# The end of the qkv stage: diagonal products for the last value block, a new order of the last key taps, and norms inside the stage

## The diff under test

The last value block's 3x3 convolution on the last unit is made wholly by 18 diagonal products, on TensorE in the attention stage, and ScalarE moves the two banks out there. From slot 24 of the last unit VectorE's taps go block by block instead of two blocks interleaved, so that the last key block's transposes come in slot 33 instead of 35. The second value block has five of its eight taps at the end of the stage and three at the start of the projection stage. The norms are summed in the last slot; their reciprocal, their spreading by products and the row scalings stand in the qkv stage, between the first and the last Gram products of the last unit. The stores of the last two value blocks are issued in later stages and waited for there. Two buffers of the projection stage change their place, and a small part of its padding moves from GpSimd to VectorE.

```diff
 # stage_qkv, VectorE
+                    if at(t, UNITS - 1) and s >= TURN_AT:          # TURN_AT = 24
+                        for n in range(2):
+                            if s == SLOTS - 1 and n == 0:
+                                dve.wait_ge(sq_done, UNITS * QK)
+                                V.tensor_reduce(tot[:, 0, :], nrm[:, :, :], AX.X, ALU.add).then_inc(fin, 1)
+                            tap(t, par, *IN_TURN[2 * (s - TURN_AT) + n])
...
             run(dve, step)
+            u, par = UNITS - 1, (UNITS - 1) % 2
+            dve.wait_ge(root_done, 1)
+            V.tensor_scalar(tot[:, 1, :], tot[:, 1, :], 1e-12, None, ALU.max).then_inc(fin, 1)
+            tap(u, par, QO - 2, 1)
+            dve.wait_ge(fin, 2)
+            V.reciprocal(inv_norm[:, :], tot[:, 1, :]).then_inc(fin, 1)
+            for k in range(2, EARLY_TAPS + 1):                     # EARLY_TAPS = 5
+                tap(u, par, QO - 2, k)
+            bridge.rest = range(EARLY_TAPS + 1, ROUND + 1)
+            dve.wait_ge(qnorm, 1)
+            V.tensor_tensor(rows[:, 0], bridge.norms[0:PAIR, 0, 0:NPAIR], tq[:, :], ALU.mult).then_inc(rows_made, 1)
+            dve.wait_ge(halves, 3)
+            dve.wait_ge(rows_made, 1)
+            for s in range(2):
+                V.tensor_scalar(rows[:, 1 + s], rows[:, 0], bridge.half[:, s:s + 1], None, ALU.mult)
 # stage_qkv, ScalarE
-            act.wait_ge(upper_done, 1)
-            nc.scalar.activation(dw[:, ring((UNITS - 1) % 2, QO - 1), 0:UPPER * PW], qbank[0][:, 0, 0:UPPER * PW],
-                                 ACT.Identity, bias=bd[:, QO - 1:QO]).then_inc(upper_out, 1)
             act.wait_ge(fin, 1)
             nc.scalar.activation(tot[:, 1, :], tot[:, 0, :], ACT.Sqrt).then_inc(root_done, 1)
+            first_tap(UNITS - 1, (UNITS - 1) % 2, QO - 1)
+            act.wait_ge(knorm, 1)
+            nc.scalar.activation(bridge.colk, bridge.norms[0:PAIR, 1, 0:C], ACT.Copy)
 # stage_qkv, TensorE
-                        if s % JPO == 3 and s >= 15:
+                        if at(t, UNITS - 1) and s == LAST_TURN:        # LAST_TURN = 33
+                            transposes(t, par, QK - 1)
+                        elif s % JPO == 3 and s >= 15 and not (at(t, UNITS - 1) and s > LAST_TURN):
                             transposes(t, par, (s - 15) // JPO)
...
+            grams(UNITS - 1, 0, LAST_GRAM)                             # LAST_GRAM = 4
+            pe.wait_ge(fin, 3)
...                                  # the norms' 12 + 12 products, as they stood in the attention stage
+            grams(UNITS - 1, LAST_GRAM, NPX + 1)
 # stage_qkv, DMA queue of SyncE
-                sp.wait_ge(v_out[i], 16 * UNITS)
+                sp.wait_ge(v_out[i], 16 * (UNITS - 1))
 # stage_attention, TensorE
-            for n, (h, b, shift) in enumerate(OVERLAP):
...                                  # the norms' products leave
+            for k, (r, n) in enumerate(PARTS):                         # rows 0-4 and 5-8 of the unit
+                for q in range(bridge.TAPS):
+                    y, x = q // KS, q % KS
+                    ins = nc.tensor.matmul(ubank[k][:, 0:n * PW].rearrange("p (y x) -> p y x", y=n), bridge.diag[:, q],
+                                           bridge.pool[:, r + y:r + y + n, x:x + PW], start=q == 0, stop=q == bridge.TAPS - 1)
+                ins.then_inc(products_done, 1)
             pe.wait_ge(wide_ready, 2)
 # stage_attention, ScalarE
-            act.wait_ge(knorm, 1)
-            nc.scalar.activation(colk[:, :, :].rearrange("p h n -> p (h n)"), kbank[0:PAIR, 0:C],
-                                 ACT.Copy).then_inc(knorm_out, 1)
...
+            for k, (y, n) in enumerate(PARTS):
+                act.wait_ge(products_done, k + 1)
+                nc.scalar.activation(bridge.dw[:, slot, y * PW:(y + n) * PW], ubank[k][:, 0:n * PW],
+                                     ACT.Identity, bias=bridge.bd[:, QO - 1:QO]).then_inc(products_out, 1)
 # stage_attention, VectorE
-            dve.wait_ge(qnorm, 1)
-            n = mark(V.tensor_tensor(rows[:, 0], qbank[0:PAIR, 0:NPAIR], tq[:, :], ALU.mult))
-            dve.wait_ge(halves, 3)
-            after(n)
-            mark(V.tensor_scalar(rows[:, 1], rows[:, 0], half[:, 0:1], None, ALU.mult))
-            n = mark(V.tensor_scalar(rows[:, 2], rows[:, 0], half[:, 1:2], None, ALU.mult))
-            dve.wait_ge(knorm_out, 1)
             m = mark(V.tensor_tensor(full[:, :, :], gram[0:PAIR, 0:C].rearrange("p (h n) -> p h n", h=NPAIR),
-                                     colk[:, :, :], ALU.mult))
+                                     colk, ALU.mult))
 # stage_project, VectorE
-            dve.wait_ge(zeroed, 3)
+            for k in bridge.rest:                                      # taps 6, 7, 8 of the second value block
...
+                nc.vector.scalar_tensor_tensor(acc, bridge.all_pools[:, o, y:y + bridge.LR, x:x + PW], bridge.wd[:, o, k:k + 1], acc,
+                                               ALU.mult, ALU.add).then_inc(bridge.taps_done, 1)
+            start.last_padding(nc.vector)
+            dve.wait_ge(zeroed, 5)
 # stage_project, DMA queue of SyncE
+            sp.wait_ge(bridge.taps_done, bridge.taps)
+            sp.dma_start(v_dram...[:, i, first:first + n], bridge.dw[:, slot, 0:n]).then_inc(bridge.v_out[i], 16)
...
+                if at(t, 1):
+                    for i in range(CB):
+                        sp.wait_ge(bridge.v_out[i], 16 * bridge.units)
```

More of the change, by code:

```diff
@@ L383, in qkv_start, with stage_qkv @@
     return start
-def stage_qkv(nc, start, whi, wlo, base, cols, member, ident, kern, inv_norm, v_dram, toep_dram, edge_dram, gram):
+OVERLAP = [(h, b, h * PAIR - b * P) for h in range(NPAIR) for b in range(CB)
+           if h * PAIR < (b + 1) * P and (h + 1) * PAIR > b * P]
+def stage_qkv(nc, start, bridge, whi, wlo, base, cols, member, ident, kern, inv_norm, v_dram, toep_dram, edge_dram, gram,
+              place, tq):
     HALF = 2
@@ L401, in stage_qkv @@
     UX = UR * PW
+    BEGIN = 6
     JPO = UR // 2
@@ L438, in stage_qkv @@
         tot = sb("tot", [P, 2, QK])
-        qbank = [ps(f"qb{i}", [P, 2, 512]) for i in range(NQB)]
+        qbank = [bridge.norms] + [ps(f"qb{i}", [P, 2, 512]) for i in range(1, NQB)]
         tbank = [ps(f"tb{i}", [P, 512]) for i in range(NTB)]
@@ L444, in stage_qkv @@
         averages = tbank[0]
+        bridge.dw = dw
+        bridge.colk = dw[0:PAIR, 0, 0:C]
+        bridge.rows = dw[0:PAIR, 1, 0:3 * NPAIR].rearrange("p (s h) -> p s h", s=3)
+        bridge.taps = UNITS * ALL - ROUND
         second = dw[:, :, :].rearrange("p r n -> p (r n)")[:, 0:CB * CHUNK].rearrange("p (b n) -> p b n", b=CB)
@@ L479, in by_products @@
             return at(u, UNITS - 1) and o == QO - 1
+        TURN_AT = 24
+        IN_TURN = [(o, k) for o in range(QO - 1) for k in range(1, ROUND + 1) if BEGIN + JPO * o + k - 1 >= TURN_AT]
+        TURN_TAP = 2 * (TURN_AT - 9) + 2
+        EARLY_TAPS = 5
         def ring(par, o):
@@ L488, in tap_index @@
                 return k - 1
-            if at(u, UNITS - 1) and o == QO - 1 and k > ROUND // 2:
-                return u * ALL + ROUND * o + k - 1
+            if at(u, UNITS - 1) and (o, k) in IN_TURN:
+                return u * ALL + TURN_TAP + IN_TURN.index((o, k))
             return u * ALL + ROUND * o + 2 * k - (6 if k > ROUND // 2 else 5)
@@ L550, in store @@
                     u, up = t - 1, 1 - par
+                    if at(u, UNITS - 1) and i == 1:
+                        return
                     address(sp, u * UX)
                     wait_taps(sp, u, QK + i)
-                    if by_products(u, QK + i):
-                        sp.wait_ge(upper_out, 1)
                     n = columns_of(u)
@@ L634, in first_tap @@
                                      ACT.Identity, bias=bq[:, o:o + 1], scale=UNSCALE).then_inc(bias_done, 1)
-                before, last = (u, o - RING) if o >= RING else (u - 1, o + QO - RING)
+                if by_products(u, o):
+                    return
+                before, old = (u, o - RING) if o >= RING else (u - 1, o + QO - RING)
                 if not (isinstance(before, int) and before < 0):
-                    if last < QK:
-                        act.wait_ge(tr_done, before * BANKS + 2 * last + 2)
-                        act.wait_ge(sq_done, before * QK + last + 1)
+                    if old < QK:
+                        act.wait_ge(tr_done, before * BANKS + 2 * old + 2)
+                        act.wait_ge(sq_done, before * QK + old + 1)
                     else:
-                        act.wait_ge(v_out[last - QK], before * 16 + 16)
+                        act.wait_ge(v_out[old - QK], before * 16 + 16)
                 if not at(u, 0):
@@ L709, in step @@
                     for k in range(TAPS):
-                        nc.scalar.activation(diag[:, k], ident[:, :], ACT.Copy, scale=wd[:, QO - 1, k:k + 1]).then_inc(diag_made, 1)
```

(112 more changed lines are left out.)

52 lines of the change are left out of this document (24 added, 28 removed).

## What the kernel has to compute

```python
def layer0(x, ...):                      # x: (1, 384, 192, 192), after group norm
    qkv = einsum('bchw,oc->bohw', x, w_qkv) + b_qkv          # 3*384 channels
    qkv = qkv.reshape(b, 3*c, 96, 2, 96, 2).max(axis=(3, 5))
    qkv = depthwise_conv3x3(qkv, w_dw) + b_dw                # nine taps a channel
    q, k, v = split(qkv, 3, axis=1)                          # 8 heads of 48 channels
    q = q / clip(norm(q, axis=-1), 1e-12)                    # norms over all 9216 pixels
    k = k / clip(norm(k, axis=-1), 1e-12)
    attn = (q @ k.T) * temperature                           # the Gram matrix, 48 x 48 a head
    out = sum(topk_softmax(attn, n) @ v * a_n for four n)
    return conv1x1(repeat2x2(gelu(out)), w_proj) + b_proj
# x = x + layer0(gn(x)); then layer 1: a 13x13 depthwise conv, a 3x3 one and norms, added to x
```

## The kernel as it stood

| what | us |
|---|---|
| median of three runs | 2805.25 |
| lowest and highest | 2804.01, 2806.19 |
| the profiled execution's own time | 2805.38 |
| its span in the trace | 2803.6 |
| TensorE busy in the span | 2589.8 (92%) |
| VectorE busy in the span | 2504.7 (89%) |
| ScalarE busy in the span | 1520.3 (54%) |

### Its profile

One profiled execution on the slowest core, in us unless ns is written; L12 is line 12 of the kernel. 1 busy time (PEld: TensorE's weight loads), 2 busy tenths in 40 slices (PEclk: granted clock), 3 DMA queues, 4 the chain that ended last, 5 costly groups with the idle time before them and its releaser, 6 DMA issues. The chain is left out here.

```text
span 2803.6 us, 51095 instructions
## 1 busy us (share of the span) xinstructions
PE 2589.8 (92%) x17366; PEld 1877.6 (67%) x17366; DVE 2504.7 (89%) x3508; ACT 1520.3 (54%) x1991; POOL 91.4 (3%) x156
## 2 busy tenths in 40 slices
PE   0079999999999999999999699998899999999998
PEld 0045666666666666666666466666799999999997
DVE  7868999999999999999999799998888888888884
ACT  0454445454555544554423377777566666666663
POOL 0010000000000000000000100000200000000000
PEclk9999999999999999999999899998899999999999
DMA  9973112322332223223000499998999999999996
GB/s 394 414 248 109 52 57 82 109 77 85 103 96 77 81 93 106 87 70 98 29 18 7 185 364 369 366 369 299 261 282 289 292 296 301 293 288 290 289 288 184
DMA packets 339047, 546.39 MB, mean 195 GB/s; under 512 B 126486, under 2 KB 237900, under 8 KB 338892
## 3 DMA queue, kind: packets, MB, share of 16 engines
q1 hardware_dynamic: 311648, 463.69, 52.5%
q10 hardware_dynamic: 26764, 79.19, 8.4%
q0 software_dynamic: 480, 1.51, 0.2%
HBM read 363.88 MB, written 180.44 MB: 194 GB/s over the span
## 5 line engine op out<-in xcount | busy, mean ns | idle before, releaser
L978 PE MATMUL qk_qb<-qk_xhi,whi 128*128 128x384 f16 x2592 | 846.3, 327 | 9.2 <-DVE qk_pool L840 8.5
L978 PE MATMUL qk_qb<-qk_xlo,whi 128*128 128x384 f16 x2592 | 846.2, 326 | 0.0
L978 PE MATMUL qk_qb<-qk_xhi,wlo 128*128 128x384 f16 x2592 | 846.0, 326 | 0.0
L855 DVE SCALAR_TENSOR_TENSOR qk_dw<-qk_pool,qk_wd,qk_dw 128x768 f32<-128x768 f32 (+2 forms) x864 | 836.1, 1011 | 4.3 <-ACT qk_dw L648 4.2
L840 DVE TENSOR_REDUCE qk_pool<-qk_qb 128x192 f32<-128x768 f32 x432 | 414.0, 958 | 67.7 <-PE qk_qb L978 51.5
L978 PEld LDWEIGHTS qk_qb<-qk_xhi,whi 128*128 128x128 f16 x2592 | 254.0, 98 | 173.0 <-issue 6.5
L978 PEld LDWEIGHTS qk_qb<-qk_xhi,wlo 128*128 128x128 f16 x2592 | 253.9, 98 | 168.3 <-issue 1.2
L978 PEld LDWEIGHTS qk_qb<-qk_xlo,whi 128*128 128x128 f16 x2592 | 253.9, 98 | 162.7 <-issue 0.8
L1889 PE MATMUL cv_cb<-cv_hi,cv_toep 128*128 128x288 f16 x1536 | 349.2, 288 | 9.5 <-ACT cv_res L1760 7.4
L1760 ACT ACTIVATE cv_res<-cv_cb,cv_cst 128x288 f32<-128x288 f32 x384 | 187.3, 501 | 298.6 <-PE cv_cb L1895 238.6
L1895 PE MATMUL cv_cb<-cv_hi_next,cv_toep 128*128 128x288 f16 x1536 | 347.3, 287 | 0.0
(11 more groups left out here) (220 smaller groups left out, 3595.9 us busy)
## 6 DMA issues: line engine op xcount, KB each, us to landing
cv_toep<-toeplitz_scratch SPq DMA_DIRECT2D x384, 256.0 KB, 6.9
cv_raw<-patch_scratch SPq DMA_DIRECT2D x192, 325.0 KB, 7.6
pr_xb<-in_x SPq DMA_DIRECT2D x24, 2304.0 KB, 12.6
out<-cv_rows ACTq DMA_DIRECT2D x72, 768.0 KB, 7.2
st_x<-in_x SPq DMA_DIRECT2D x23, 2304.0 KB, 18.1
qk_xf<-in_x SPq DMA_DIRECT2D x69, 768.0 KB, 4.2
patch_scratch<-cv_raw SPq DMA_DIRECT2D x39, 832.0 KB, 11.8
patch_scratch<-pr_turned SPq DMA_DIRECT2D x36, 832.0 KB, 11.9
```

Of the source, the lines that this page charges most:

```text
L855: V.scalar_tensor_tensor(acc, pool[:, o, r + y:r + y + n, x:x + PW], wd[:, o, k:k + 1], acc, ALU.mult, ALU.add).then_inc(taps_done, 1)
L978: ins = nc.tensor.matmul(qbank[s % NQB][:, h, 0:2 * W], w[:, b, o * P:(o + 1) * P], x[:, par, j // 2, b, at_row:at_row + 2 * W], start=n = ...
```

## A guess before measuring

VectorE's tail was taken to bound the end of the qkv stage. Savings of 8.2 + 2.2 + 1.2 + 3 = 14.6 us, up to 18.5, were taken as 16.5, giving 2788.8 us, between 2784 and 2794.5.

## Measured

Run time went down by 0.59%.

The changed kernel takes 2789.88 us in the median of four runs (2787.14 to 2789.97), against 2805.72 us before: a ratio of 0.9941 with a 95% interval of 0.9929 to 0.9954, or 15.8 us less. The forecast was 2788.8 us. The profiled execution is the fastest of the four, 2787.14 us with a span of 2785.2 us, so about 2.5 us of the 18.4 us by which its trace is shorter than the trace of before is not in the medians.

The account below looks back on a forecast made before the run.

Parts of the forecast that it names:

- The tail: End of the qkv stage: VectorE's taps behind the last maximum bound it; moving eleven starts the next stage 8.2 us earlier.
- The last maximum was to come 0.9 us later: End of the qkv stage: last maximum about 0.9 us later, because the last key transposes now stand ahead of it.
- The attention chain: Attention stage, start to twelve products: about 17.6 us instead of 19.8, 2.2 saved, GpSimd's fill holding only the negated maximum.
- The diagonal products: TensorE in the attention stage: about 13.5 us for all rows, off the chain.
- They keep TensorE awake: Diagonal products keep TensorE awake: the twelve products shrink by about 1.2 us, the projection's head by about 3 us.
- Up to 18.5 us if GpSimd holds nothing: Attention stage: if GpSimd's fill holds no scaling, the total gain rises from 14.6 to up to 18.5 us; 16.5 taken.
- strongest way to the other side: Attention stage: TensorE at half clock through all diagonal products, 27 us, tail not shrinking, about 2812 us; chance of slower 0.03.

## Looking back

### Why the time was as forecast, and where the forecast's steps were wrong

The forecast was 16.5 us less and 15.8 us were measured, inside the range. The main cause of the gain is the shorter tail, 8.4 us in the trace, with 2.6 us from the attention stage. But that the sum came so close is luck, as two kinds of errors cancel: 4.2 us of a clock that did not come and 1.9 us that were added for a case that did not come, against a gain of 4 to 6 us outside the stretch that nobody had counted. With the new small buffer placed so that all other early buffers stayed where they were, the changed kernel took 2794.22 us, 5.4 us over the forecast.

- **The tail, forecast 8.2 us: it held.** The forecast said that VectorE's taps behind the last maximum bound the end of the qkv stage, and that moving eleven of them away, with the last stores' wait, brings the next stage 8.2 us forward. From the last maximum to the attention stage the trace shows 19.15 us before and 10.7 us after, 8.4 us less. VectorE's own part fell from 16.1 to 9.5 us; the rest is what stood between it and the next stage, where the kernel before waited 2.0 us for a store of v to land. No run put that wait back alone. The last maximum was to come 0.9 us later; with the buffers at the same addresses the qkv stage up to it took 1381.7 us before and 1381.6 us after, so this does not show. With eleven taps put back on VectorE, eight of them over nine rows instead of four, 15 taps in a row took 17.2 us, the tail 22.55 us, and the kernel 10.1 us more. What ends the tail now is mostly TensorE: it waited 1.97 us for the reciprocals, and its last 24 Gram passes took 3.15 us at a mean clock of 0.68 (2.20 us at full clock and 4.05 us at 0.51 in other runs). In the run with 2.20 us VectorE was the last to end and the tail took 9.8 us.
- **The attention chain, forecast 2.2 us: it held, and for the reason given.** The forecast said that GpSimd's padding fill, which ended 6.2 us after the stage's start, would hold the negated maximum. That scaling of four elements a partition took 3.52 us and ended at 1541.55, 0.02 us behind the fill; with the fill moved behind the chain it took 0.17 us, the chain 3.2 us less, and the kernel's median was 2.9 us lower, with ranges that overlap. From the stage's start to the twelve products that end the chain it was 17.2 us, against 19.8 us before and 17.6 us forecast. The Trainium skill's page "SBUF — State Buffer", section "Who interferes with whom", says that VectorE in its two-port mode, which a scaling by a scalar can enter, and GpSimd lock a shared pair of ports for a whole instruction, and that the later one waits; the trace agrees that one waits for the other to end, with 3.52 us beside a fill and 0.17 us without one.
- **The diagonal products, forecast 13.5 us and off the path: they held.** They took 13.29 us at a granted clock of 1.00 and ended 3.87 us before the chain did.
- **"They keep TensorE awake", forecast 1.2 + 3 us: this step failed.** TensorE idled for 3.87 us between the diagonal products and the end of VectorE's chain. The granted clock was 0.50 behind it, the twelve products took 2.88 us as before, and the projection's head, the stretch from its first product to VectorE's first add, took 10.1 instead of 9.4 us. The 0.7 us are not the change's for sure: the head took 10.2 us in the kernel before with nothing but its buffers moved. The 3 us were also too large from the start: the head ran at a mean clock of 0.81 over 9.6 us, so the lower clock can have cost at most 0.19 x 9.6 = 1.8 us there. With five more products in the gap the twelve took 1.58 us, but the clock fell again at the change of stages, the head took 9.3 us, and the kernel's median was 2.75 us lower, with ranges that overlap. That the idle time made the clock fall is not shown: behind the same 3.87 us the twelve products took 1.62 us in another run of the same work. What is shown is that work which ends 3.87 us before the chain did not hold the clock in the measured kernel.
- **"Up to 18.5 us if GpSimd holds nothing", of which the forecast took about half: this did not come.** The named steps add up to 14.6 us; the forecast of 16.5 us put 1.9 us on top for the case that the fill holds no scaling. It held one, for 3.52 us.
- **What was missing: the addresses, 4 to 6 us.** The forecast took the rest of the kernel as unchanged. A new buffer of 32 bytes a partition, placed ahead of the image and weight buffers, moved them all, and the statistics stage's loads went from 410 to 421 GB/s, the stage from 151.8 to 147.7 us, and ScalarE's wait for a load early in the qkv stage from 17.0 to 9.3 us. An unused buffer of that size in the kernel before gave 6.1 us (2805.77 to 2799.70 us); taking the shift out of the changed kernel cost 4.3 us (2789.88 to 2794.22 us). The depthwise stage took 0.8 us more, and the loads of its weights 7.6 instead of 6.9 us to land.

So the change without the shift is worth 10 to 12 us (9.8 us with the shift in both kernels, 11.95 us without it in either), 4.5 to 6.7 us less than the forecast's 16.5 us, and the shift makes up the difference. The forecast's strongest way to the other side, half clock through all diagonal products, did not come: they began 0.32 us behind other work and ran at full speed.

### What to carry to other kernels

A stage's tail on one engine is worth moving when the other engines have idle time behind it; price it by the time that the moved operations take in turn (four taps took 4.50 us from start to start, 1.12 us each), and look again at what ends the stage then. Do not count on work on TensorE to keep its clock up when it ends before the critical chain does: here it ended 3.87 us before, and the clock was at its lower level behind it in one run and not in another. A window's loss to the clock is one less its mean clock, times its length, no more (0.19 x 9.6 us here). After any change of the buffers, compare stages that the change does not touch: 32 bytes more in front of the large buffers moved this kernel by 4 to 6 us, and would have been credited to the change.

### What the runs showed of the hardware

Moving all buffers by 32 bytes within a partition changed the rate of the transfers into them. The statistics stage's image buffer starts 224 bytes past a multiple of 256 before (62,944), on a multiple with the shift of 32 bytes (62,976), and 32 bytes past one with 64 (63,008); these addresses are those of the compiled kernels. The stage took 151.8, 147.7 and 150.8 us in these, at 410, 421 and 411 GB/s, and in four more runs with the shift of 32 bytes 147.7 to 148.0 us at 419 GB/s. For the loads of the depthwise weights it is the other way round: they start on a multiple of 256 before. Median times from issue to landing, before:

```profile
cv_toep<-toeplitz_scratch SPq DMA_DIRECT2D x384, 256.0 KB, 6.9
```

and in the changed kernel, where they start 32 bytes past it:

```profile
cv_toep<-toeplitz_scratch SPq DMA_DIRECT2D x384, 256.0 KB, 7.6
```

With the shift of 32 bytes they took 7.3 to 7.8 us over all runs, and 7.3 us with 64.

The Trainium skill's page "DMA: Bandwidth & Descriptors", section "How a descriptor splits into AXI transactions", says that a descriptor that does not start on a multiple of 256 bytes begins with a transaction from the boundary below it, whose unused bytes still cost. The page tells this of bytes that are fetched; here it was the destination that moved. For the two buffers above these runs agree on which starts are fast. They do not agree on the size: by that account 32 bytes past a boundary costs one beat of 32 bytes and 224 bytes seven, an estimate from the page, and the statistics stage was about equally slow with both. Nor do the depthwise stage's image loads follow the boundary: they start 192 bytes past a multiple of 256 before, 224 past it with 32 bytes more and on it with 64, and took 7.6, 8.0 and 7.8 us. So a boundary of 256 bytes is not shown to be the cause; why the rates differ stays open, as no run moved one buffer alone.

The lower clock came at different points of runs with the same program order: after the same 3.87 us of idle time the twelve products took 2.88 us in the changed kernel (granted clock 0.50) and 1.62 us in the same kernel with its buffers where they were before:

```profile
1559.83 1.62 PE L1191 MATMUL at_obank<-ident,at_wide 96*128 96x96 f32 x12 [3.87 <-DVE at_wide L1173]
```
